# The first half's hat functions of a sampled attention, computed on GpSimd instead of VectorE

### What is the reference?

```python
off = (Qp @ Woff.T + boff)                       # one offset for each query, head and of NK = 5 points
loc_x = jnp.mod(ref + off + loc, sign_lens)
ix = ((loc_x / (key_len - 1) * 2.0 - 1.0 + 1.0) * key_len - 1.0) / 2.0
x0 = jnp.floor(ix); dx = ix - x0
sk = 0.5 * ((1 - dx) * gather(Kh, x0) + dx * gather(Kh, x0 + 1))
sv = 0.5 * ((1 - dx) * gather(Vh, x0) + dx * gather(Vh, x0 + 1))
attn = softmax(einsum('bhqd,bhqkd->bhqk', Qh / sqrt(HD), sk))
ctx = einsum('bhqk,bhqkd->bhqd', attn, sv)
x = x + ctx @ Wo.T + bo
```

### Which lines change?

For the first half (`c == 0`) VectorE no longer makes the ten hats; GpSimd does, with the same operation and the same semaphores, as the last thing in its program. The second half stays on VectorE.

```diff
@@ d7_vector(dve, h, c)
             for n in range(2 * NK):
                 hh, k = divmod(n, NK)
                 yield h + d7_chunk(k, hh)
-                nc.vector.tensor_scalar(d7_hat[n], d7_hat[n], -1.0, 0.0, ALU.add, ALU.min).wait_op(d7_abs, 2 * NK * c + n + 1, GE).then_inc(d7_hat_ready, 1)
+                if c == 1:
+                    nc.vector.tensor_scalar(d7_hat[n], d7_hat[n], -1.0, 0.0, ALU.add, ALU.min).wait_op(d7_abs, 2 * NK * c + n + 1, GE).then_inc(d7_hat_ready, 1)
                 if n in behind:
                     work, half = behind[n]
@@ new, and called last in later_gpsimd(pool)
+        def d7_hats_gpsimd(pool):
+            for n in range(2 * NK):
+                nc.gpsimd.tensor_scalar(d7_hat[n], d7_hat[n], -1.0, 0.0, ALU.add, ALU.min).wait_op(d7_abs, n + 1, GE).then_inc(d7_hat_ready, 1)
+
             lnc_gpsimd(pool, ln_index(0, 3), na)
             lnc_gpsimd(pool, ln_index(0, 4), nb)
+            d7_hats_gpsimd(pool)
```

### What did one profiled run look like?

The page is one execution under the profiler, slowest core; times in us unless marked ns, Lnnn a source line. Parts: engine busy times, 40 slices in busy tenths (PEclk is TensorE's granted clock), DMA queues, the critical chain, the costliest instruction groups (busy, mean ns, idle before and its releaser), DMA issues.

```text
span 475.4 us, 16854 instructions; the slowest of 8 cores (465.4 to 475.4 us)
## 1 busy us (share of the span) xinstructions
PE 390.0 (82%) x7068; PEld 253.8 (53%) x7068; DVE 266.4 (56%) x1054; ACT 161.4 (34%) x594; POOL 57.2 (12%) x183
## 2 busy tenths in 40 slices
PE   4768889879888889899998888888889657775897
PEld 3554455444545445566655555445777544452575
DVE  0533644565665566677755665665553565353654
ACT  2053342332444332333333233344233343263111
POOL 1460104222111000124012002000000000000000
PEclk9876985895999997999998779995995656785899
DMA  5501332323320000000000000000000000000000
GB/s 130 181 2 42 96 111 77 107 84 104 89 77 3 3 3 3 3 2 3 3 4 3 1 3 3 3 3 1 2 1 1 3 1 1 0 4 0 1 2 11
DMA packets 4107, 13.94 MB, mean 29 GB/s; under 512 B 576, under 2 KB 704, under 8 KB 4032
## 3 DMA queue, kind: packets, MB, share of 16 engines
q1 hardware_dynamic: 4032, 12.87, 9.5%
HBM read 12.73 MB, written 0.13 MB: 27 GB/s over the span
## 4 chain that ended last, share of the span: by engine, by line
PE 49%; DVE 26%; ACT 16%; issue 7%; DMA 1%; SPq 0%; DVEq 0%; ACTq 0%
PE ps L792 6%; PE ps L798 5%; PE ps L810 4%; ACT l_p L865 4%; PE ps L831 4%; DVE l_pt L854 3%; ACT l_tt L861 3%; DVE l_uv L845 3%; DVE l_ct L847 3%; ACT l_tc L863 2%; DVE l_nmax L852 2%; DVE l_tt L846 2%; DVE l_hm L850 2%; PE ps L305 2%; PE ps L1079 2%
## 5 line engine op out<-in xcount | busy, mean ns | idle before, releaser
L792 PE MATMUL ps<-l_fill 128*128 128x384 bf16 x278 | 74.0, 377 | 2.1 <-DVE b_h L1701 1.1
L792 PEld LDWEIGHTS ps<-l_fill 128*128 128x128 bf16 x278 | 24.2, 107 | 26.6 <-issue 18.1
L865 ACT ACTIVATE l_p<-ps,l_nmax 128x65 f32<-128x65 f32 x64 | 20.3, 317 | 51.9 <-DVE l_nmax L852 51.7
L845 DVE SCALAR_TENSOR_TENSOR l_uv<-l_tt 128x64 f32<-128x64 f32 x64 | 14.3, 224 | 36.3 <-ACT l_tt L861 36.2
L810 PE MATMUL ps<-l_cq,l_hm 128*4 128x64 f32 x512 | 20.2, 233 | 14.0 <-DVE l_hm L850 11.7
L868 ACT ACTIVATE l_y<-ps,l_rcp 128x32 f32<-128x32 f32 x64 | 18.4, 288 | 39.1 <-PE ps L831 36.8
L861 ACT ACTIVATE l_tt<-ps 128x96 f32<-128x96 f32 x64 | 16.1, 251 | 44.6 <-PE ps L798 44.6
L798 PE MATMUL ps<-pack_lstm,l_attn 128*4 128x128 f32 x504 | 27.6, 294 | 3.5 <-DVE l_attn L857 2.1
L815 PE MATMUL ps<-pack_lstm,l_hm 128*32 128x128 f32 x512 | 29.1, 302 | 0.0
L776 PE MATMUL ps<-pack_lstm,xn 128*4 128x128 f32 x512 | 28.6, 300 | 0.3 <-DVE xn L192 0.3
L787 PE MATMUL ps<-pack_lstm,l_hm 128*4 128x128 f32 x504 | 28.4, 300 | 0.0
(11 more groups left out here) (397 smaller groups left out, 827.7 us busy)
## 6 DMA issues: line engine op xcount, KB each, us to landing
pack_moe<-in_moe SPq DMA_DIRECT2D x16, 433.0 KB, 3.4
pack_mid<-in_mid SPq DMA_DIRECT2D x2, 485.5 KB, 4.0
pack_mid<-in_mid SPq DMA_DIRECT2D x2, 485.0 KB, 4.2
pack_lstm<-in_lstm SPq DMA_DIRECT2D x1, 832.0 KB, 5.7
pack_setup<-in_setup SPq DMA_DIRECT2D x1, 802.5 KB, 5.1
pack_keys<-in_keys SPq DMA_DIRECT2D x1, 528.0 KB, 7.1
pack_attn<-in_attn SPq DMA_DIRECT2D x1, 520.5 KB, 7.9
pack_first<-in_first SPq DMA_DIRECT2D x1, 448.0 KB, 3.6
```

What stands on the lines that cost most here:

```text
L792: nc.tensor.matmul(ps[:, bank, 128:128 + FILL], l_fill16[:, 0:128], l_fill16[:, 0:FILL], start=True, stop=True)
L845: nc.vector.scalar_tensor_tensor(l_uv[:, :, :], l_tt[:, 0:2, :], 1.0, l_tt[:, 2:5:2, :], ALU.add, ALU.mult).wait_op(l_tanh_ready, t + 1, G ...
L865: nc.scalar.activation(l_p[:, :], score, ACT.Exp, bias=l_nmax[:, :], accum_out=l_sum[:, :]).wait_op(l_max_ready, t + 1, GE).then_inc(l_exp ...
```

### How long did it take before?

| | |
|---|---|
| median of 3 runs | 475.69 us (475.63 to 478.03) |
| profiled execution, its own time | 476.99 us |
| span of its slowest core, core 6 | 475.4 us |
| spans of the 8 cores | 465.4 to 475.4 us |
| busy on core 6: PE, DVE, ACT, POOL | 390.0, 266.4, 161.4, 57.2 us |
| chain that ended last: PE, DVE, ACT, issue | 49%, 26%, 16%, 7% |
| mean granted TensorE clock of core 6 | 0.846 |

### What was predicted before the run?

No engine alone was taken to bound the stretch; TensorE alternates both halves' work in fixed order. Terms 0.7 + 1.0 + 0.2 - 0.2 = +1.7 us on 475.69 gave 477.4 us, range 475.8 to 479.6.

### Did it help?

Slower: a run takes 1.2% more time than it did.

The kernel takes 482.56 us (median of 5 runs, 481.0 to 485.07) where the one before took 476.43 us: 1.24% longer, ratio 1.0124 with a 95% interval of 1.0066 to 1.0182, or about 3 to 9 us. The kernel is slower, by more than the range foresaw.

A forecast was written before the change was run, and what follows sets the result against it.

The forecast's parts named there:

- A hat takes about 1.48 us on GpSimd: First half's hats: line through 527 ns for 128 columns and 846 ns for 256 gives 1.48 us for 512.
- the forecast 1.7 us: Whole kernel: first hat 0.7, fifth 1.0, eighth 0.2, less 0.2 us return, +1.7 us on 475.69 us.
- It costs time only where the samples follow closely: First half's ten hats: each lands about 1.05 us later, costing time only where TensorE's samples follow closely.
- The two close hats: First hat, ahead of the mLSTM's gate rows, +0.7 us; fifth, ahead of scores and the mLSTM's normaliser, +1.0 us.
- 0.2 us for the eighth hat: Of the hats other than the first and fifth, the forecast allowed 0.2 us for the eighth.
- VectorE's freed time returns some 0.4 us, of which the tenth hat eats most, leaving a gain of 0.2 us: FFN's normalised input starts about 0.4 us sooner; late tenth hat holds the second scores, leaving 0.2 us of gain.
- The strongest way to the other side: Not slower if GpSimd needs about 0.8 us a hat: first terms about 0.1 and 0.35, return whole, about 475.4 us.
- slower by over 0.5%: Whole-kernel outcome given chance 0.35, beside 0.60 for within 0.5% and 0.05 for faster by over 0.5%.

### Why was the prediction wrong: right waits, hats priced too short?

**Main cause.** The kernel became 1.24% slower (476.43 to 482.56 us) because a hat takes 1.92 us on GpSimd and 0.43 us on VectorE, and at four of the ten hats (the first, fifth, eighth and tenth) the longer step lies on the path that sets the end. In the profiled executions the stage from the first absolute value to the second half's FFN up-projection took 37.17 us in place of 32.90 us (median of the cores; 32.4 to 33.0 us before, 37.1 to 37.3 us after), which is 4.3 us of the loss. With only the first, fifth and tenth hats on GpSimd the stage was 3.35 us longer than before; with only the other seven, 0.79 us; with GpSimd doing about the same amount on a scratch tile and the hats left on VectorE, 0.22 us. With ten GpSimd hats of one operation, 1.48 us long (the subtraction left out, so that all hats are zero), the loss was 2.55 us, about 0.43 us less at each of the four places.

**"A hat takes about 1.48 us on GpSimd": wrong, and this is the step that failed.** It was worked out from two rows of a multiplication by a constant, 527 ns for 128 columns and 846 ns for 256. The line was right for what it described: a GpSimd tensor_scalar with one operation took 1.49 us for 512 columns. But the hat has two operations, a subtraction and a minimum, and that took 1.92 us; over 256 columns the two-operation form took 1.07 us, so it costs (1.92 - 1.07) / 256 = 3.3 ns a column against 2.5 ns. The price was missing 0.43 us, at four places on the path: 1.7 us of the 2.6 us by which the stage's 4.3 us exceed the forecast 1.7 us.

**How much slower than VectorE.** The same instruction over the same tile took 1.92 us on GpSimd and 0.43 us on VectorE, 4.5 times as long. The Trainium skill, page "GPSIMD Engine Reference", section "4.1 Engine selection", calls elementwise work with one input on GpSimd roughly line-rate. These 1.92 us against 0.43 us do not agree with that, and the measurement decides.

**"It costs time only where the samples follow closely": right.** TensorE stood 1.25 us for the first hat and 1.87 us for the fifth, in place of 0 and 0.33 us. The second, third and fourth hats cost nothing: with seven hats moved, the fifth samples began 13.07 us after the first absolute value, as before at 13.08 us. The ninth hat made TensorE wait 0.38 us, but the 1.40 us for which VectorE later waits for the tenth samples cover that. The two close hats were foreseen at 0.7 and 1.0 us and were 1.31 and 1.54 us. Most of each gap is the length of the hat: with hats of 1.48 us they were 0.85 and 1.11 us. The rest lies in the hand-overs that the forecast left out at the first hat: 0.08 us from the end of the absolute value to GpSimd's start, and some 0.15 us from GpSimd's end to TensorE's start.

**"0.2 us for the eighth hat": too small.** TensorE waited 0.69 us for it. With hats of 1.48 us that wait was 0.25 us, so the term was about right for the hat that was assumed.

**"VectorE's freed time returns some 0.4 us, of which the tenth hat eats most, leaving a gain of 0.2 us": wrong in its sign.** The FFN's normalised input did come earlier by what had held it: it began 1.57 us after the variance product of its norm in place of 2.44 us, so 0.87 us were gained there. But the scores of the second group of heads stand behind the FFN's first steps on VectorE, the copy that feeds the FFN's up-projection stands behind their exponential on ScalarE, and they wait for the tenth samples, which hang on ScalarE's table load and the tenth hat, not on VectorE. So nothing of the 0.87 us arrived, and between the variance product and the up-projection 0.39 us were added. The wait that ended last had moved to the tenth hat; the freed engine had 1.40 us of idle time ahead of those scores. With hats of 1.48 us the stretch from the variance product to the up-projection was 0.04 us shorter than before, so even then the gain was next to nothing.

**Not in the sum at all: 0.32 us on VectorE.** The step of the mLSTM's normaliser on line 1538 took 0.545 us in place of 0.224 us, on all 8 cores, and `l_h` hangs on it. It begins 0.14 us after the sixth hat does on GpSimd (378.55 against 378.41), and with GpSimd busy only later than that, as in the kernel with the scratch tile, or with the sixth hat back on VectorE, it took 0.22 us again. With GpSimd hats of 1.48 us in place of 1.92 us it took the same 0.545 us. Of the 2.6 us between forecast and stage this and the four times 0.43 us leave some 0.5 us: small excesses at the first, fifth and eighth hats, and the gain of 0.2 us that did not come.

**The strongest way to the other side** was a hat of 0.8 us. It was the wrong side of the same unknown: the price of the hat was what was open, and it went up, not down. The prediction's own terms for that case, 0.1 + 0.35 - 0.4 us, give +0.05 us, so about 475.7 us and not the 475.4 us that it names. The range ended at 479.6 us, and the chance of "slower by over 0.5%" was put at 0.35.

**What stays open.** The stage explains 4.3 us, and the measured difference is 3 to 9 us, 6.1 us by the medians; no run shows where the other 1.9 us come from, or whether they are noise. The mean over the cores was 475.0 us in the three executions that the ratio rests on, against 469.8 and 470.5 us for the kernel before in two later series: 4.5 to 5.1 us more, nearer the stage's 4.3 us, but not measured side by side. Against the forecast of 477.4 us a further 0.7 us is the base, 475.69 us in three executions and 476.43 us in five. With seven hats on GpSimd the kernel was slower by 1.6 us at least by its slowest core, 0.8 us more than its stage shows, and no run traces this either; its mean over the cores was 1.62 us longer, with standard errors of 0.6 and 0.3 us, which does not exclude 0.8 us. Later stretches take one of two lengths by the granted clock, 11.50 us at 0.80 or 13.80 us at 0.62 in the kernel before; whether the change also shifts how often the slowest core gets the long one was not tried.

### What carries over to other kernels?

An idle engine is not a free one: what counts is how long the moved step takes there, and how soon its result is awaited. Price it from a row of the same form, with the same number of operations and not only the same size. Then go chunk by chunk through the order of the waiting engine: here three hats of ten carried 3.35 of 4.27 us, and the time that VectorE got back ended in front of a wait for the slow step itself.

### What did the runs show of the hardware that was not expected?

- **A second operation is not free on GpSimd.** tensor_scalar over 128x512 f32 took 1.49 us with one operation and 1.92 us with two; on VectorE the form with two took 0.43 us.
- **Two short VectorE steps that began just behind an operation of GpSimd's were held.** Line 1538 began 0.14 us behind GpSimd and ended 0.69 us after GpSimd's start (0.545 us in place of 0.224 us). Line 1626, in the kernel with GpSimd busy on a scratch tile, began 0.27 us behind and ended 0.62 us after GpSimd's start (0.35 us in place of 0.16 us); with the first, fifth and tenth hats on GpSimd it began 0.03 us behind the tenth on six of the eight cores and took 0.60 us there. GpSimd's operations lasted 1.9 to 2.0 us, and with a GpSimd operation of 1.49 us line 1538 took the same 0.545 us, so between these two the delay did not go by their length. VectorE's next steps had their usual lengths. The Trainium skill, page "SBUF — State Buffer", section "Who interferes with whom", says that of the two engines the second to issue is blocked fully until the first finishes, where VectorE is in a two-port mode. The trace does not name the mode of line 1538; if it was such a mode, by this rule the step would have ended after 380.33 us, GpSimd's end. It ended at 379.10 us: that such a step is slowed agrees with the trace, that it waits for the whole operation does not.
